# Block-diagonal stacked keys: shifted score products on all 128 rows, with three key sets and a shorter lead

## The chip, the cores and the metric

The kernel runs on the 8 cores of one Trainium2 chip, one launch. A core owns one quarter (512 queries) of one of the two batches and has its whole batch (2048 rows) as input. The metric is the device time in microseconds of the slowest core.

## What is computed

A block of two layers, each followed by a layer norm: linear attention with a feed-forward part, then softmax attention with a mixture of experts. The change touches the softmax attention alone:

```python
Q = (hs @ q_w + q_b).reshape(B, S, H, HD).transpose(0, 2, 1, 3)
K = (hs @ k_w + k_b).reshape(B, S, H, KPH).transpose(0, 2, 1, 3)
V = (hs @ v_w + v_b).reshape(B, S, H, KPH).transpose(0, 2, 1, 3)
scores = jnp.einsum('bhsk,bhtk->bhst', Q[..., :KPH], K) / math.sqrt(KPH)
attn = jax.nn.softmax(scores, axis=-1)
ao = jnp.einsum('bhst,bhtv->bhsv', attn, V)
```

There are H = 16 heads with KPH = 8 columns each, S = 2048 keys, and 512 queries on a core.

## The kernel before

Three stages follow each other: `linear_attention_stage` (to about 530 us), `softmax_attention_stage` (to about 892 us) and `experts_stage`.

The first stage leaves, for every head, queries and keys split in a high and a low part in DRAM. Three pairs of parts (high·high, low·high, high·low) stacked on each other make 24 rows (RAW_ROWS), so one product with 24 rows in the sum gives a score in nearly full precision. Eight more rows of the key stack hold the constant -1; two of them face two rows of the query stack that receive the query's largest score (high and low part), so that a product over 26 rows gives the score less its maximum, the shifted score. A stack has RG = 32 rows. In SBUF there are four of them above each other (GROUPS = 4): `qs` holds the same query stack four times, `ks` holds the keys 0 to 511 on the first 32 rows, 512 to 1023 on the next, and so on. `SETS` heads are held at a time.

For each head TensorE does four kinds of work, all issued in one order that is written out by hand (the last loop of the `tensor` block):

- **raw**, L1327: queries of one tile on 128 partitions, 512 keys in a row; two of these products (a unit) fill 1024 columns of PSUM, and VectorE takes their maximum (L1252). 8 units a head, two PSUM slots.
- **turn**, L1337: the maxima of a head are turned into a row; VectorE (L1259) finishes them, GpSimd splits them (L1230, L1232), and SyncE writes them into the rows of `qs` with 8 DMAs (`load_shift`, L1170).
- **shifted**, L1371: 128 keys on the partitions, 512 queries in a row, 16 of them a head, into three PSUM banks; ScalarE takes the exponential (L1306) into `pt`.
- **weigh**, L1385: four products, one for each of four key tiles, on four column groups of 32; each is two matmul records in the trace, since it is in full fp32. Four of these groups of 8 records finish a head; ScalarE takes them out (L1299) and `sum_parts` (L1347) adds the column groups.

A quad is one pass of that loop: four shifted products, two raw units, one weigh group. Raw units run ahead of the shifted products by `LEAD` units (14). A turn stands behind the second raw unit of the following head, and the first shifted product of a head waits for that head's `load_shift`:

```python
if c == 0:
    pe.wait_ge(shift_ld[h % 2], (h // 2 + 1) * SHIFT_LD)
```

SyncE's queue holds the loads of stacks, of experts' weights (one expert at a time, two places in `w_in`), of the expert constants, and the 8 DMAs of each `load_shift`, in program order. GpSimd splits the experts' weights between two splits of maxima.

Of the kernel before, what the change touches and what calls it, by code (L numbers as in the profile page):

```python
# [1024 lines left out]
VM = 32  # L1025
PARTIALS = P // VM
QUADS = KEY_TILES // PARTIALS
SETS = 4
FOUR = 4
PT = 10  # L1030
SHIFT_BANKS = 3

K_ROWS, Q_ROWS = (0, 1, 0), (0, 0, 1)
STACKED = len(K_ROWS)
RAW_ROWS = STACKED * KPH
LEAD = UNITS + 6

# [64 lines left out]
def softmax_attention_stage(nc, a, scratch, w1, w2, ec):  # L1102
# [4 lines left out]
    with ctx:  # L1107
# [7 lines left out]
            return ctx.enter_context(nc.semaphore(name))  # L1115

        qs = sb("qs", [P, SETS, ST], F32R)
        ks = sb("ks", [P, SETS, ST], F32R)
        v_all = sb("v_all", [P, KEY_TILES, H, VW])
        w_in = sb("w_in", [P, 2, FOUR, 512])  # L1120
        v_in = w_in[:, 1, :, :].rearrange("p i (c n) -> p (i c) n", n=LAT)
        pt = sb("pt", [P, PT, ST])
        tops = sb("tops", [P, 2, 2, NT])
        top = sb("top", [NT, 2, P])
        top_rows = sb("top_rows", [NT, 2, 2, P], F32R)
        av_out = sb("av_out", [P, 2, ST])
        pick = sb("pick", [P, VW])
        sums = sb("sums", [P, H, NT, VW])
        ao_rows = w_in[:, (E - 2) % 2, 0, :].rearrange("p (t h d) -> p t h d", t=NT, h=H)
        shares = sb("shares", [P, H, NT, 1])  # L1130

        S1 = [ps(f"raw{i}", [P, 1024]) for i in range(2)]
# [3 lines left out]

        stack_ld = [sem(f"stack_ld{h}") for h in range(H)]
        shift_ld = [sem(f"shift_ld{i}") for i in range(2)]
        w_ld = [sem(f"b_w_ld{i}") for i in range(2)]
        w_split = sem("w_split")  # L1140
        picked, av_clear = sem("picked"), sem("av_clear")
        v_ld, v_set = sem("v_ld"), sem("v_set")
        slot_full, slot_taken = sem("slot_full"), sem("slot_taken")
# [5 lines left out]
        STACK_LD = 16 * 2  # L1149
        SHIFT_LD = 16 * 2 * GROUPS  # L1150
        UNIT_SPLITS = 2 * FOUR

        @block.sync
        def _(sp):
            def load_stack(h):

                if h >= SETS:
                    sp.wait_ge(shifted_full, (h - SETS + 1) * KEY_TILES)
                sp.dma_start(qs[:, h % SETS, :].bitcast(F32), scratch["q"][h].rearrange("j d s -> (j d) s")
                             .rearrange("(o r) s -> o r s", o=1).broadcast_to([GROUPS, RG, ST])).then_inc(stack_ld[h], 16)  # L1160
                sp.dma_start(ks[:, h % SETS, :].bitcast(F32), scratch["k"][h].rearrange("j d (g s) -> g (j d) s", g=GROUPS))\
                  .then_inc(stack_ld[h], 16)

# [9 lines left out]
            def load_weights(e):  # L1173

                if e >= 2:
                    sp.wait_ge(w_split, (e - 1) * UNIT_SPLITS)
                elif e == 1:
                    sp.wait_ge(v_set, 2)
                sp.dma_start(w_in[:, e % 2, 0:2, :], a["L0_ffn_w1"][e].rearrange("(c p) n -> p c n", p=P)).then_inc(w_ld[e % 2], 16)
                sp.dma_start(w_in[:, e % 2, 2:4, :].rearrange("p i (j d) -> p (i j) d", d=D),  # L1180
                             a["L0_ffn_w2"][e].rearrange("(j p) d -> p j d", p=P)).then_inc(w_ld[e % 2], 16)

            load_stack(0)
            sp.dma_start(v_in, scratch["v"]).then_inc(v_ld, 16)
            for h in range(1, SETS):
                load_stack(h)
            load_weights(0)
            load_expert_constants(sp, a, ec)
            load_weights(1)
            for h in range(H):  # L1190
                load_shift(h)
                if h + SETS - 1 < H and h:
                    load_stack(h + SETS - 1)
                if h >= 2 and h % 2 == 0 and h // 2 + 1 < E:
                    load_weights(h // 2 + 1)

        @block.gpsimd
        def _(pool):
            pool.memset(v_all[:, :, :, :], 1.0).then_inc(v_set, 1)
            pool.memset(ec.ident[:, :], 0.0).then_inc(ec.made, 1)  # L1200
            pool.wait_ge(ec.made, 1)
            pool.affine_select(out=ec.ident[:, :], in_=ec.ident[:, :], compare_op=ALU.not_equal, fill=1.0, base=0,
                               pattern=[[-1, P]], channel_multiplier=1).then_inc(ec.made, 1)
            pool.wait_ge(v_set, 1)
            pool.wait_ge(v_ld, 16)
            pool.tensor_copy(v_all[:, :, :, 0:KPH].rearrange("p c h d -> p (c h) d"),
                             v_in.rearrange("p c (h d) -> p (c h) d", d=KPH)).then_inc(v_set, 1)
            pool.memset(pick[:, :], 0.0).then_inc(picked, 1)
            for q in range(PARTIALS):
                pool.wait_ge(picked, q + 1)  # L1210
                pool.affine_select(out=pick[:, :], in_=pick[:, :], compare_op=ALU.not_equal, fill=1.0, base=-q * VM,
                                   pattern=[[-1, VW]], channel_multiplier=1).then_inc(picked, 1)

            def split_weights(n):

                e, u = divmod(n, FOUR)
                if u == 0:
                    pool.wait_ge(w_ld[e % 2], 32 * (e // 2 + 1))
                w = w1[:, e, u, :, :] if u < 2 else w2[:, e, u - 2, :, :]
                pool.tensor_copy(w[:, 0, :], w_in[:, e % 2, u, :]).then_inc(w_split, 1)  # L1220
                pool.wait_ge(w_split, n * 2 + 1)
                pool.tensor_tensor(w[:, 1, :], w_in[:, e % 2, u, :], w[:, 0, :], ALU.subtract).then_inc(w_split, 1)
# [12 lines left out]
            for h in range(H):  # L1235
                split_tops(h)
                upto = min(E * FOUR, (h + 1) * E * FOUR // (H - 1))
                for n in range(done, upto):
                    split_weights(n)
                done = upto  # L1240
            make_expert_constants(pool, ec)

        @block.vector
        def _(v):
            v.memset(AV[:, :], 0.0).then_inc(av_clear, 1)

            def maxima(h, u):
# [34 lines left out]
            take_rows(H - 1)  # L1282
            take_sums(H - 3)
            take_sums(H - 2)
            v.wait_ge(w_split, (E - 1) * UNIT_SPLITS)
# [8 lines left out]
        def _(s):  # L1294
# [6 lines left out]
            for r in range(H * KEY_TILES):  # L1301
                s.wait_ge(shifted_full, r + 1)

                if r >= PT:
                    s.wait_ge(av_quad, (r - PT) // PARTIALS + 1)
                s.activation(pt[:, r % PT, :], S2[r % SHIFT_BANKS][:, :], ACT.Exp, scale=KPH ** -0.5).then_inc(exp_done, 1)  # L1306
# [5 lines left out]
        def _(pe):  # L1312
# [5 lines left out]
            def raw(h, u):  # L1318
# [5 lines left out]
                for part in range(2):  # L1324
                    g = 2 * half + part
                    rows = slice(g * RG, g * RG + RAW_ROWS)
                    last = pe.matmul(into[:, part * 512:(part + 1) * 512], qs[rows, h % SETS, tile * P:(tile + 1) * P],  # L1327
                                     ks[rows, h % SETS, :], start=True, stop=True)
                last.then_inc(slot_full, 1)

            def turn_tops(h):
# [29 lines left out]
            def shifted(r):  # L1361
                if r >= H * KEY_TILES:
                    return
                h, c = divmod(r, KEY_TILES)
                i, g = divmod(c, GROUPS)
# [27 lines left out]
            for k in range(H * QUADS):  # L1393
# [337 lines left out]
```

## Time and profile before

| | us |
|---|---|
| median of 3 runs | 1009.63 |
| lowest and highest | 1008.81, 1010.93 |
| the profiled execution | 1006.48 |
| its span on the slowest core (core 0) | 1004.7 |
| spans of the eight cores | 998.2 to 1004.7 |

Over the whole span TensorE is busy for 884.5 us (88%), VectorE 503.1 us, ScalarE 352.8 us and GpSimd 137.1 us. The profile also gives the TensorE clock that was granted, as a share of full speed. Full speed is 2.4 GHz; the clock has two levels, so 0.50 in a stretch means 1.2 GHz throughout. A row such as `PE ... x8` of the timeline merges eight like instructions that follow each other, and the bracket behind it says how long the engine was idle and what it waited for.

### The profile page before, as it was taken

The numbers are of one execution on the slowest core, as the hardware profiler recorded it, in microseconds if no ns is written. First come the engines' busy times: TensorE is split into PE (matmuls) and PEld (weight loads), VectorE is DVE, ScalarE is ACT, GpSimd is POOL, SyncE is SP. The second block draws the span as 40 slices with busy tenths as digits, with TensorE's granted clock in tenths as the row PEclk, the third lists the DMA queues.
The fourth block names the chain that finished last, engine by engine and source line by source line (L and its number), as shares of the span: only waits on it lengthen the run. The fifth ranks groups of instructions, "written<-read, shape, count | busy, mean of one in ns | idle before, by whom it ended". The sixth has DMA issues, their size and how long they took to land. (4 is left out here: it accounts for less than half of the span.)

```text
span 1004.7 us, 13699 instructions; the slowest of 8 cores (998.2 to 1004.7 us)
## 1 busy us (share of the span) xinstructions
PE 884.5 (88%) x5440; PEld 609.3 (61%) x5440; DVE 503.1 (50%) x939; ACT 352.8 (35%) x604; POOL 137.1 (14%) x179
## 2 busy tenths in 40 slices
PE   2999999999999999999871278999998989989997
PEld 1788888888888888898760022232232223248796
DVE  5645555545555464544443445545555555036556
ACT  1812355124442253422210044444445444522221
POOL 2450110002000010000102111311321222000000
PEclk9999999999999999999975555555555555559999
DMA  7410010000100001000005412032032020000000
GB/s 218 113 55 1 1 43 1 1 1 22 64 1 1 2 32 32 2 1 1 14 31 155 91 59 71 22 77 69 25 74 69 28 65 2 1 1 1 1 1 22
DMA packets 31168, 36.92 MB, mean 37 GB/s; under 512 B 12536, under 2 KB 19968, under 8 KB 30848
## 3 DMA queue, kind: packets, MB, share of 16 engines
q1 hardware_dynamic: 27568, 29.15, 10.4%
q0 software_dynamic: 1872, 6.82, 2.2%
q8 instruction: 43, 0.70, 0.3%
q10 hardware_dynamic: 1664, 0.07, 0.1%
q14 instruction: 21, 0.17, 0.1%
HBM read 28.96 MB, written 6.82 MB: 36 GB/s over the span
## 5 line engine op out<-in xcount | busy, mean ns | idle before, releaser
L1252 DVE TENSOR_REDUCE tops<-raw 128x1 f32<-128x1024 f32 x128 | 154.1, 1222 | 149.9 <-PE raw L1327 148.4
L1306 ACT ACTIVATE pt<-shifted 128x512 f32<-128x512 f32 x256 | 135.4, 599 | 184.2 <-PE shifted L1371 184.2
L1371 PE MATMUL shifted<-qs,ks 26*128 26x512 f32 x256 | 126.6, 779 | 45.0 <-DMA qs<-top_rows 31.7
L1371 PEld LDWEIGHTS shifted<-qs,ks 26*128 26x128 f32 x256 | 48.6, 285 | 181.0 <-issue 82.9
L1327 PE MATMUL raw<-ks,qs 24*128 24x512 f32 x256 | 100.1, 758 | 25.0 <-DMA ks<-k_parts 17.9
L1385 PE MATMUL av<-pt,v_all 128*9 128x512 f32 x512 | 120.5, 1034 | 0.0
L847 PE MATMUL num_den<-vt,work 128*128 128x65 f32 x512 | 71.2, 262 | 0.0
L847 PEld LDWEIGHTS num_den<-vt,work 128*128 128x128 f32 x512 | 67.3, 192 | 0.0
L1327 PEld LDWEIGHTS raw<-ks,qs 24*128 24x128 f32 x256 | 38.4, 291 | 37.8 <-DVE tops L1252 18.8
L737 PE MATMUL upd<-wo,work 128*128 128x256 f32 x256 | 58.0, 379 | 0.8 <-ACT work L661 0.8
L844 PE MATMUL num_den<-state,qT 128*128 128x130 f32 x256 | 55.4, 298 | 1.1 <-ACT work L680 1.1
L737 PEld LDWEIGHTS upd<-wo,work 128*128 128x128 f32 x256 | 47.6, 190 | 8.2 <-issue 1.4
L399 DVE TENSOR_TENSOR work<-kq,causal 128x512 f32<-128x512 f32 x64 | 41.1, 683 | 21.0 <-PE kq L808 21.0
L779 PE MATMUL acc<-wv,feat_parts 128*128 128x512 f32 x192 | 50.9, 403 | 0.0
L1668 PE MATMUL h<-w,h 128*128 128x256 f32 x384 | 47.9, 285 | 2.4 <-DVE moe L1558 2.4
L1668 PEld LDWEIGHTS h<-w,h 128*128 128x128 f32 x384 | 47.6, 193 | 3.4 <-DVE h L1502 2.8
L1642 PE MATMUL h<-mla_parts,w 128*128 128x512 f32 x192 | 48.0, 406 | 0.1
L680 ACT ACTIVATE work<-turn 128x512 f32<-128x512 f32 x32 | 19.1, 598 | 79.7 <-PE turn L725 79.7
L1620 ACT ACTIVATE gelu<-h,b 128x512 f32<-128x512 f32 x32 | 22.0, 688 | 63.8 <-PE h L1642 62.0
L656 ACT ACTIVATE vt<-acc 128x512 f32<-128x512 f32 x32 | 19.1, 596 | 71.5 <-PE acc L779 71.4
L419 DVE TENSOR_SCALAR den<-num_den 128x8 f32<-128x8 f32 x32 | 5.3, 167 | 74.7 <-PE num_den L847 74.4
L1642 PEld LDWEIGHTS h<-mla_parts,w 128*128 128x128 f32 x192 | 36.6, 194 | 9.3 <-ACT gelu L1620 0.5
(193 smaller groups left out, 1389.3 us busy)
## 6 DMA issues: line engine op xcount, KB each, us to landing
w_in<-in_L_ffn_w SPq DMA_DIRECT2D x16, 512.0 KB, 9.3
qs<-q_parts SPq DMA_DIRECT2D x16, 256.0 KB
ks<-k_parts SPq DMA_DIRECT2D x16, 256.0 KB
k_parts<-parts SPq DMA_DIRECT2D x12, 256.0 KB, 3.0
x<-in_x POOLq DMA_DIRECT2D x4, 512.0 KB, 4.5
x<-in_L_attn_Wf POOLq DMA_DIRECT2D x4, 512.0 KB, 4.4
qs<-top_rows SPq DMA_DIRECT2D x128, 2.0 KB
x_norm<-in_x POOLq DMA_DIRECT2D x3, 512.0 KB, 5.2
```

What stands on the lines that cost most here:

```text
L399: v.tensor_tensor(att[:, 8 * (q // 2) + q % 2:8 * (q // 2) + 8:2, :], KQ[q % 2][:, :].rearrange("p (h s) -> p h s", h=4), causal[:, :].rea ...
L737: last = pe.matmul(dst, lhs(c), rhs(c), start=(c == 0), stop=(c == chunks - 1))
L779: last = pe.matmul(A[half][:, :], feat_parts[:, i, c, ch * P:(ch + 1) * P], wv[:, j, c, half * 512:half * 512 + 512], start=(c == 0 and i ...
L844: pe.matmul(into, qT[:, pair, ch * P:(ch + 1) * P], state[:, pair, :, :].rearrange("p o w -> p (o w)"), start=True, stop=False)
L847: last = pe.matmul(into[:, o * (DH + 1):(o + 1) * (DH + 1)], att[:, 2 * pair + o, :], vt[:, 2 * pair + o, :], start=False, stop=(o == 1))
L1252: v.tensor_reduce(tops[:, h % 2, half, tile:tile + 1], S1[n % 2][:, :], axis=AX.X, op=ALU.max).then_inc(slot_taken, 1)
L1306: s.activation(pt[:, r % PT, :], S2[r % SHIFT_BANKS][:, :], ACT.Exp, scale=KPH ** -0.5).then_inc(exp_done, 1)
L1327: last = pe.matmul(into[:, part * 512:(part + 1) * 512], qs[rows, h % SETS, tile * P:(tile + 1) * P], ks[rows, h % SETS, :], start=True, s ...
L1371: pe.matmul(S2[r % SHIFT_BANKS][:, :], ks[rows, h % SETS, i * P:(i + 1) * P], qs[rows, h % SETS, :], start=True, stop=True).then_inc(shift ...
L1385: last = pe.matmul(AV[q * VM:q * VM + VW, :], v_all[:, q * (T // GROUPS // P) + quad, h, :], pt[:, r % PT, :], start=(quad == 0), stop=(qu ...
L1642: last = pe.matmul(A[j % 2][:, :], w1[:, e, c, w, j * P:(j + 1) * P], mla_parts[:, m, c, :], start=(c == 0 and i == 0), stop=(c == DC - 1 ...
L1668: last = pe.matmul(H2[t][:, 0:D], h1[:, e % 2, h, j, t * P:(t + 1) * P], w2[:, e, j // 2, w, (j % 2) * D:(j % 2 + 1) * D], start=(j == 0 a ...
```

## The change

`ks` becomes four times as wide: a set is 128 rows by all 2048 keys. Each group of 512 keys still stands on its own 32 rows, in its own 512 columns; everything else of the set is zero and stays zero, set once at the start of the stage by VectorE (set 0) and GpSimd (sets 1 and 2). A shifted product now reads all 128 rows of 128 columns of `ks` and all 128 rows of `qs`; the three groups with zeros add nothing. Raw products still read 24 rows of one group.

To make room, there are three sets in place of four, 8 buffers of exponentials in place of 10, the experts' weights come in pieces of 128x512 into three places, and the values are loaded into the last four `pt` buffers. The lead is 12 raw units in place of 14. Keys are loaded with four DMAs a head, and the load of the second head's stack waits for the first's to land. The key tiles of a weigh group are now four neighbours.

```diff
-SETS = 4
+SETS = 3
 FOUR = 4
-PT = 10
+PT = 8
+W_SLOTS = 3
+W_PER_HEAD = 3
...
-LEAD = UNITS + 6
+LEAD = UNITS + 4
...
-        ks = sb("ks", [P, SETS, ST], F32R)
+        ks = sb("ks", [P, SETS, T], F32R)
...
-        w_in = sb("w_in", [P, 2, FOUR, 512])
-        v_in = w_in[:, 1, :, :].rearrange("p i (c n) -> p (i c) n", n=LAT)
+        w_in = sb("w_in", [P, W_SLOTS, 512])
         pt = sb("pt", [P, PT, ST])
+        v_in = pt[:, PT - FOUR:PT, :].rearrange("p i (c n) -> p (i c) n", n=LAT)
...
                 if h >= SETS:
                     sp.wait_ge(shifted_full, (h - SETS + 1) * KEY_TILES)
+                else:
+                    sp.wait_ge(k_clear, h + 1)
...
-                sp.dma_start(ks[:, h % SETS, :].bitcast(F32), scratch["k"][h].rearrange("j d (g s) -> g (j d) s", g=GROUPS))\
-                  .then_inc(stack_ld[h], 16)
+                for g in range(GROUPS):
+                    cols = slice(g * ST, (g + 1) * ST)
+                    sp.dma_start(ks[g * RG:(g + 1) * RG, h % SETS, cols].bitcast(F32),
+                                 scratch["k"][h].rearrange("j d t -> (j d) t")[:, cols]).then_inc(stack_ld[h], 16)
...
             load_stack(0)
+            sp.wait_ge(stack_ld[0], STACK_LD)
+            load_stack(1)
             sp.dma_start(v_in, scratch["v"]).then_inc(v_ld, 16)
-            for h in range(1, SETS):
+            for h in range(2, SETS):
                 load_stack(h)
-            load_weights(0)
+            for n in range(W_SLOTS):
+                load_weights(n)
             load_expert_constants(sp, a, ec)
-            load_weights(1)
+            n = W_SLOTS
...
         @block.gpsimd
         def _(pool):
+            for i in range(1, SETS):
+                pool.wait_ge(k_clear, i)
+                pool.memset(ks[:, i, :].bitcast(F32), 0.0).then_inc(k_clear, 1)
             pool.memset(v_all[:, :, :, :], 1.0).then_inc(v_set, 1)
...
         @block.vector
         def _(v):
+            v.memset(ks[:, 0, :].bitcast(F32), 0.0).then_inc(k_clear, 1)
             v.memset(AV[:, :], 0.0).then_inc(av_clear, 1)
...
                     last = pe.matmul(into[:, part * 512:(part + 1) * 512], qs[rows, h % SETS, tile * P:(tile + 1) * P],
-                                     ks[rows, h % SETS, :], start=True, stop=True)
+                                     ks[rows, h % SETS, g * ST:(g + 1) * ST], start=True, stop=True)
...
-                rows = slice(g * RG, g * RG + RAW_ROWS + 2)
-                pe.matmul(S2[r % SHIFT_BANKS][:, :], ks[rows, h % SETS, i * P:(i + 1) * P], qs[rows, h % SETS, :],
+                pe.matmul(S2[r % SHIFT_BANKS][:, :], ks[:, h % SETS, c * P:(c + 1) * P], qs[:, h % SETS, :],
                           start=True, stop=True).then_inc(shifted_full, 1)
...
-                    last = pe.matmul(AV[q * VM:q * VM + VW, :], v_all[:, q * (T // GROUPS // P) + quad, h, :],
+                    last = pe.matmul(AV[q * VM:q * VM + VW, :], v_all[:, quad * PARTIALS + q, h, :],
                                      pt[:, r % PT, :], start=(quad == 0), stop=(quad == QUADS - 1))
...
             weigh(H * QUADS - 1)
+            for i in range(LEAD + 2 * H * QUADS, (H + 1) * UNITS + SUMMED_AFTER):
+                ahead(i)
             sum_parts(H - 1)
```

The order on TensorE from the turn of one head to the first shifted product of the next. Before, from the raw unit ahead of the turn (L1337); the last row is that first shifted product, which waits for the DMAs:

```order
L1327 MATMUL raw<-ks,qs 128x512 x2
L1337 MATMUL raw<-c_ident,tops 4x128 x2
L1371 MATMUL shifted<-qs,ks 128x512 x2
L1327 MATMUL raw<-ks,qs 128x512 x2
L1371 MATMUL shifted<-qs,ks 128x512
L1385 MATMUL av<-pt,v_all 9x512 x4
L1371 MATMUL shifted<-qs,ks 128x512
L1327 MATMUL raw<-ks,qs 128x512 x2
L1371 MATMUL shifted<-qs,ks 128x512 x2
L1327 MATMUL raw<-ks,qs 128x512 x2
L1371 MATMUL shifted<-qs,ks 128x512
L1385 MATMUL av<-pt,v_all 9x512 x4
```

Now, for the same piece, with the first shifted product of the next head as its last row:

```order
L1344 MATMUL raw<-ks,qs 128x512 x2
L1354 MATMUL raw<-c_ident,tops 4x128 x2
L1386 MATMUL shifted<-qs,ks 128x512 x2
L1344 MATMUL raw<-ks,qs 128x512 x2
L1386 MATMUL shifted<-qs,ks 128x512
L1400 MATMUL av<-pt,v_all 9x512 x4
L1386 MATMUL shifted<-qs,ks 128x512
```

Two weigh groups stood between a turn and the shifted product that needs its result; one stands there now. The quad that left this piece stands ahead of the turn.

SyncE's queue at the start of the stage, before, up to the first `load_shift`:

```order
L1159 DMA qs<-q_parts 128x1x512
L1161 DMA ks<-k_parts 128x1x512
L1184 DMA w_in<-v_scratch 128x2048
...
L1179 DMA w_in<-in_L_ffn_w 128x2x512
L1180 DMA w_in<-in_L_ffn_w 128x4x256
L1082 DMA ow<-in_L_ffn_o_w 128x256
...
L1090 DMA rb<-in_L_ffn_router_b 128x8 x4
L1179 DMA w_in<-in_L_ffn_w 128x2x512 [waits v_set]
L1180 DMA w_in<-in_L_ffn_w 128x4x256
L1170 DMA qs<-top_rows 1x4x128 [waits rows_ready]
```

And now:

```order
L1163 DMA qs<-q_parts 128x1x512 [waits k_clear]
L1167 DMA ks<-k_parts 32x512 x4
L1163 DMA qs<-q_parts 128x1x512 [waits k_clear,stack_ld0]
L1167 DMA ks<-k_parts 32x512 x4
L1194 DMA pt<-v_scratch 128x2048
L1163 DMA qs<-q_parts 128x1x512 [waits k_clear]
L1167 DMA ks<-k_parts 32x512 x4
L1186 DMA w_in<-in_L_ffn_w 128x512 x2
L1188 DMA w_in<-in_L_ffn_w 128x2x256
L1084 DMA ow<-in_L_ffn_o_w 128x256
...
L1176 DMA qs<-top_rows 1x4x128 [waits rows_ready]
```

The first load waits for the zeros, the second for the first's landing, and a load of 1 MB of weights ahead of the first `load_shift` became three pieces of 256 KB.

## Rows read from the trace of the kernel before

**Rows 1.** The page: span, and the granted clock in 40 slices.

```profile
span 1004.7 us, 13699 instructions; the slowest of 8 cores (998.2 to 1004.7 us)
...
PEclk9999999999999999999975555555555555559999
```

**Rows 2.** Windows, core 0: busy us (instructions), PEclk, DMA share, GB/s.

```profile
300.00:400.00 100.00, 99.93 (x762) 87.62 (x760) 52.37 (x120) 35.73 (x57) 5.73 (x5) 1.00 0.05 17
583.00:866.00 283.00, 259.25 (x1075) 82.86 (x1075) 145.49 (x142) 133.91 (x254) 65.90 (x93) 0.51 0.17 46
763.04:766.45 3.41, 3.41 (x18) 0.65 (x18) 1.48 (x2) 1.53 (x4) 3.11 (x6) 0.50 0.01 1
766.45:769.86 3.41, 1.57 (x12) 0.30 (x9) 2.10 (x2) 1.77 (x4) 1.27 (x1) 1.00 0.02 4
```

**Rows 3.** Timeline of PE, head boundary to head boundary: start, us, instruction [idle before].

```profile
693.30 0.79 PE L1371 MATMUL shifted<-qs,ks 26*128 26x512 f32 x1 [0.55 <-DMA qs<-top_rows]
693.30 0.79 PE L1327 MATMUL raw<-ks,qs 24*128 24x512 f32 x2
694.02 1.88 PE L1347 MATMUL raw<-pick,av_out 128*128 128x9 f32 x8
695.83 0.79 PE L1371 MATMUL shifted<-qs,ks 26*128 26x512 f32 x2
...
703.12 0.80 PE L1327 MATMUL raw<-ks,qs 24*128 24x512 f32 x2
703.85 0.59 PE L1337 MATMUL raw<-c_ident,tops 128*4 128x128 f32 x2
704.36 0.79 PE L1371 MATMUL shifted<-qs,ks 26*128 26x512 f32 x2
...
705.99 1.90 PE L1385 MATMUL av<-pt,v_all 128*9 128x512 f32 x8
707.82 0.79 PE L1371 MATMUL shifted<-qs,ks 26*128 26x512 f32 x1
...
707.83 1.21 PE L1371 MATMUL shifted<-qs,ks 26*128 26x512 f32 x2
...
709.30 0.79 PE L1371 MATMUL shifted<-qs,ks 26*128 26x512 f32 x1 [0.26 <-ACT pt L1306]
710.02 1.90 PE L1385 MATMUL av<-pt,v_all 128*9 128x512 f32 x8
712.47 0.79 PE L1371 MATMUL shifted<-qs,ks 26*128 26x512 f32 x1 [0.55 <-DMA qs<-top_rows]
```

**Rows 4.** Timeline of the other engines behind that turn.

```profile
703.99 1.23 DVE L1252 TENSOR_REDUCE tops<-raw 128x1 f32<-128x1024 f32 x1 [1.75 <-PE raw L1327]
705.13 0.40 DVE L1259 TENSOR_REDUCE top<-raw 4x128 f32<-4x256 f32 x1
705.60 0.28 POOL L1230 CAST top_rows<-top 4x128 fp32r<-4x128 f32 x1 [14.56 <-DVE top L1259]
706.43 4.95 SPq L1170 DMA_DIRECT2D qs<-top_rows  x8
```

**Rows 5.** Timeline of PE: first shifted product of heads 0 and 15, last weigh group.

```profile
582.95 0.80 PE L1371 MATMUL shifted<-qs,ks 26*128 26x512 f32 x3 [20.98 <-DMA qs<-top_rows]
...
865.80 0.79 PE L1371 MATMUL shifted<-qs,ks 26*128 26x512 f32 x1 [0.57 <-DMA qs<-top_rows]
...
885.04 1.90 PE L1385 MATMUL av<-pt,v_all 128*9 128x512 f32 x8
```

**Rows 6.** Timeline of the stage's start.

```profile
535.80 0.65 SPq L1159 DMA_DIRECT2D qs<-q_parts  x1
535.98 0.48 DVE L1245 MEMSET av<- 128x512 f32 x1 [7.50 <-PEq L63]
...
572.21 24.95 SPq L1170 DMA_DIRECT2D qs<-top_rows  x16
```

**Rows 7.** Timeline of PE in the stretch that Rows 2 show at full clock.

```profile
766.80 0.49 PE L1371 MATMUL shifted<-qs,ks 26*128 26x512 f32 x1 [0.25 <-ACT pt L1306]
767.23 1.05 PE L1385 MATMUL av<-pt,v_all 128*9 128x512 f32 x8
770.00 0.79 PE L1371 MATMUL shifted<-qs,ks 26*128 26x512 f32 x1 [1.73 <-DMA qs<-top_rows]
```

More of the change, by code:

```diff
@@ L1128, in softmax_attention_stage @@
         sums = sb("sums", [P, H, NT, VW])
-        ao_rows = w_in[:, (E - 2) % 2, 0, :].rearrange("p (t h d) -> p t h d", t=NT, h=H)
+        ao_rows = w_in[:, 0, :].rearrange("p (t h d) -> p t h d", t=NT, h=H)
         shares = sb("shares", [P, H, NT, 1])
@@ L1138, in softmax_attention_stage @@
         shift_ld = [sem(f"shift_ld{i}") for i in range(2)]
-        w_ld = [sem(f"b_w_ld{i}") for i in range(2)]
+        w_ld = [sem(f"b_w_ld{i}") for i in range(W_SLOTS)]
         w_split = sem("w_split")
@@ L1142, in softmax_attention_stage @@
         v_ld, v_set = sem("v_ld"), sem("v_set")
+        k_clear = sem("k_clear")
         slot_full, slot_taken = sem("slot_full"), sem("slot_taken")
@@ L1148, in softmax_attention_stage @@
         block = ctx.enter_context(nc.Block())
-        STACK_LD = 16 * 2
+        STACK_LD = 16 * (1 + GROUPS)
         SHIFT_LD = 16 * 2 * GROUPS
-        UNIT_SPLITS = 2 * FOUR
         @block.sync
@@ L1171, in load_shift, with load_weights @@
                                      top_rows[:, h % 2, i, :].bitcast(F32)).then_inc(shift_ld[h % 2], 16)
[L1173 to L1181, printed above, removed]
+            def load_weights(n):
+                if n >= W_SLOTS:
+                    sp.wait_ge(w_split, (n - W_SLOTS + 1) * 2)
+                e, u = divmod(n, FOUR)
+                place = w_in[:, n % W_SLOTS, :]
+                if u < 2:
+                    sp.dma_start(place, a["L0_ffn_w1"][e][u * P:(u + 1) * P, :]).then_inc(w_ld[n % W_SLOTS], 16)
+                else:
+                    sp.dma_start(place.rearrange("p (j d) -> p j d", d=D),
+                                 a["L0_ffn_w2"][e].rearrange("(j p) d -> p j d", p=P)[:, 2 * (u - 2):2 * (u - 1), :]).then_inc(w_ld[n % W_SLOTS], 16)
             load_stack(0)
+            sp.wait_ge(stack_ld[0], STACK_LD)
+            load_stack(1)
             sp.dma_start(v_in, scratch["v"]).then_inc(v_ld, 16)
-            for h in range(1, SETS):
+            for h in range(2, SETS):
                 load_stack(h)
-            load_weights(0)
+            for n in range(W_SLOTS):
+                load_weights(n)
             load_expert_constants(sp, a, ec)
-            load_weights(1)
+            n = W_SLOTS
             for h in range(H):
@@ L1193, in _ @@
                     load_stack(h + SETS - 1)
-                if h >= 2 and h % 2 == 0 and h // 2 + 1 < E:
-                    load_weights(h // 2 + 1)
+                while n < min(E * FOUR, W_PER_HEAD * (h + 2)):
+                    load_weights(n)
+                    n += 1
         @block.gpsimd
         def _(pool):
+            for i in range(1, SETS):
+                pool.wait_ge(k_clear, i)
+                pool.memset(ks[:, i, :].bitcast(F32), 0.0).then_inc(k_clear, 1)
             pool.memset(v_all[:, :, :, :], 1.0).then_inc(v_set, 1)
@@ L1216, in split_weights @@
                 e, u = divmod(n, FOUR)
-                if u == 0:
-                    pool.wait_ge(w_ld[e % 2], 32 * (e // 2 + 1))
+                pool.wait_ge(w_ld[n % W_SLOTS], 16 * (n // W_SLOTS + 1))
                 w = w1[:, e, u, :, :] if u < 2 else w2[:, e, u - 2, :, :]
-                pool.tensor_copy(w[:, 0, :], w_in[:, e % 2, u, :]).then_inc(w_split, 1)
+                pool.tensor_copy(w[:, 0, :], w_in[:, n % W_SLOTS, :]).then_inc(w_split, 1)
                 pool.wait_ge(w_split, n * 2 + 1)
-                pool.tensor_tensor(w[:, 1, :], w_in[:, e % 2, u, :], w[:, 0, :], ALU.subtract).then_inc(w_split, 1)
+                pool.tensor_tensor(w[:, 1, :], w_in[:, n % W_SLOTS, :], w[:, 0, :], ALU.subtract).then_inc(w_split, 1)
             def split_tops(h):
@@ L1236, in _ @@
                 split_tops(h)
-                upto = min(E * FOUR, (h + 1) * E * FOUR // (H - 1))
+                upto = min(E * FOUR, W_PER_HEAD * (h + 1))
                 for n in range(done, upto):
@@ L1284, in _ @@
             take_sums(H - 2)
-            v.wait_ge(w_split, (E - 1) * UNIT_SPLITS)
+            v.wait_ge(w_split, E * FOUR * 2)
             weigh_outputs(slice(0, H - 1), H - 1, 1)
@@ L1302, in _ @@
                 s.wait_ge(shifted_full, r + 1)
+                if r == PT - FOUR:
+                    s.wait_ge(v_set, 2)
                 if r >= PT:
@@ L1364, in shifted @@
                 h, c = divmod(r, KEY_TILES)
-                i, g = divmod(c, GROUPS)
                 if c == 0:
```

## The prediction

> **What bounds the kernel now.** I read the granted clock first. The first and last stages run at full clock, the softmax stage, in slices 22 to 36, at half [rows 1]. Then the windows: from 583 to 866 us TensorE is busy for 259 of 283 us at a clock of 0.51, VectorE for 145, ScalarE for 134 [rows 2]. So this stage is TensorE's, but not evenly: the timeline of one head shows where it stops. The first shifted product of each head waits 0.55 us for the DMAs that write its maximum [rows 3]. Heads begin 19.17 us apart (693.30 to 712.47), and this distance consists of two pieces in series:
>
> - From the head's first shifted product to the raw unit ahead of the next turn, 693.30 to 703.12, is 9.82 us. TensorE sets that.
> - From that raw unit to the next head's first shifted product, 703.12 to 712.47, is 9.35 us. This is a chain through other engines: raw unit, maximum on VectorE (1.23 us), the turned rows (0.40), the split on GpSimd, and then eight DMA issues on SyncE that take 4.95 us, with about 1.1 us to land [rows 4]. TensorE fills the time with two quads, and just fails to: hence the 0.55 us.
>
> Whatever TensorE does in the second piece is nearly free; whatever stands in the first is paid in full. The fifteen distances from head 0 to head 15 add up to 865.80 - 582.95 = 282.85 us [rows 5]. They are what I compute anew.
>
> **What the change moves into the first piece.** With a lead of 12 the turn stands two raw units, one quad, later; the shifted product that needs it stays where it was. The order shows one weigh group instead of two behind the turn. So the chain of 9.35 us now covers one quad less, and the first piece holds three quads instead of two. That alone is a quad per head: 4.03 us, from the weigh group at 705.99 to the one at 710.02 [rows 3].
>
> **What a shifted product costs on all rows.** Today it takes a group of 32 rows and shares the array: at 693.30 one shifted and two raw products, on groups of their own, start together and all take 0.79 us. Two shifted products that must follow each other cost 1.21 - 0.79 = 0.42 us more [rows 3]. On all 128 rows nothing shares with it, so 0.42 us is the least that each costs. Then there is the change of shape. A 24-row product followed by one on all rows: the turn starts 0.73 us after the raw unit (703.12 to 703.85); the sums start 0.72 us after the products on 32 rows (693.30 to 694.02); a weigh group starts 0.72 us after the shifted product (709.30 to 710.02). The engine waits for nothing else there, so a switch costs 0.30 us above the 0.42. No row shows an all-row product followed by a 24-row product of this type and size; the bounds are 0.42 (the switch is free) and 0.73. I take 0.72, since three switches between other shapes cost it and the weigh group also holds the next shape back beyond its own work. The order now alternates shifted, raw, shifted, weigh, so every quad has five such switches.
>
> The Trainium skill, "TensorE: Matmul & The Clock Gate", section "Why this matters for your kernels", speaks against this change: a product over 32 rows takes as long as one over 128, and small products gain by running side by side. It measures 3.07 for four row groups; as an estimate from that, four shifted products would cost 4 x 0.42 / 3.07 = 0.55 us today and 1.68 now, or 72 us over 64 quads. The rows agree on the direction, and they make the loss larger, because they hold the raw products and the switches too.
>
> **The new distance.** From a head's first shifted product to the raw unit ahead of the turn the new order has 13 shifted products, 6 raw units, 3 weigh groups and the sums. Three shifted products are followed by another one, 3 x 0.42 = 1.3; ten by another shape, 10 x 0.72 = 7.2; the raw units 6 x 0.73 = 4.4; the weigh groups 3 x 1.83 (705.99 to 707.82) = 5.5; the sums 1.81 (694.02 to 695.83). Together 20.1 us, and with the chain of 9.35 us 29.5 us, 10.3 more than now. Fifteen times that is 442 us. The first two distances have no sums, the first only two weigh groups, the last runs out of raw units: I take off 10 for these. 432 - 283 = **+149 us**. The chain keeps its DMAs, so TensorE stands still in each head for 9.35 - (0.73 + 0.51 + 0.42 + 0.72 + 0.73 + 0.72 + 1.83) = 3.7 us, where it was 0.55.
>
> **The clock.** The reason to expect a gain is that full rows bring the clock up. The first stage, with most products on 64 or 128 rows and busy for 99.9 of 100 us, has 1.00; this one, 92% busy, has 0.51 [rows 2]. Inside the stage core 0 rose to 1.00 once, at 766.45, after a stretch without a gap, and lost it at 769.86, while TensorE waited 1.73 us for the DMAs [rows 2, 7]. So the engine must be dense to rise and a wait brings it down. The change adds rows, but it takes density away: a switch of 0.3 us five times in a quad of 5 x 0.72 + 0.42 + 1.83 = 5.85 us, and 3.7 us of standing still per head, over twice the wait that ended the full clock. I expect half clock for nearly all of the stage, with a few lucky stretches: **-5 us**.
>
> **Smaller terms.** After the last head's first shifted product 21.1 us remain to the last weigh group's end [rows 5]; without raw units the shifted products queue at 0.42, but four exponentials a quad hold them: **-2**. At the start SyncE's first load waits for zeros on 2048 columns; VectorE clears 512 in 0.48 us, so some 1.9 us [rows 6]. Against that, SyncE has 250 KB less of weights ahead of the first `load_shift`, and the wait for the first stack to land delays the rest. Bounds -3 and +4; I take **+1**. At no cost: three more key DMAs a head (0.6 us each, in 15 us in which SyncE waits), weights in pieces (GpSimd is busy for 66 of 283 us [rows 2]), the zeros on GpSimd, and 8 buffers of exponentials (a buffer's weigh group stands ahead of the shifted product that would reuse it). If the stack for the head after next came late, a raw unit would wait; it is asked for three quads ahead.
>
> **The sum.** 149 - 5 - 2 + 1 = +143 on the profiled execution's 1006.5: 1149.5. The median of the runs shown lies 3.1 us above that execution; I predict 1153.
>
> **Rivals.**
> *The clock rises in part of each head.* For it: full rows in 16 products a head. Against: the pauses above. At full clock a shifted product gives way after 0.43 us and a weigh group after about 0.97 (1.05 less the 0.07 that overlap) [rows 7]; with 0.22 for half of 0.42 and 1.0 for the sums, the first piece is 3 x 0.22 + 16 x 0.43 + 3 x 0.97 + 1.0 = 11.5 us, not 20.1. Each head starts at half clock, because it stood still. With a third to two thirds of the piece at full clock a distance is 23.5 to 26.5: 65 to 110 us more, some 1090 to 1095.
> *The switch is free, the clock stays at half.* 19 x 0.42 + 3 x (1.83 + 0.3) + 1.8 = 16.2, and 25.5 with the chain: +95, about 1105.
> *Full clock nearly everywhere, with switches.* 11.5 + 9.0 = 20.5 a head, +20, the end 7 less: about 1022. The skill's same page, Part 1, says that throttled is the default and that activity releases it. By that rule alone the clock would be full even now, with TensorE 92% busy; the trace differs, with 0.51.
> *Faster.* This needs the full clock from the head's first product on, and free switches. Then VectorE decides, 7 maxima of 1.23, 8.6 us, and with a chain of 9.0 a head takes 17.6: -23, the end -7, about 980. It turns at 10.2 us for the first piece, or 3.4 us a quad; at full clock with switches it is 11.5.
>
> **How the numbers follow.** Forecast 0.48, clock in part 0.22, free switch 0.10, full clock with switches 0.11, faster 0.07, no change that can be told (0.2% is about what a measurement can tell) 0.02. The range leaves out the last three: 1060, below the clock rising for two thirds of a head, to 1170, where a start and a switch at their upper bounds end.
>
> **What would show it.** Right: distances of 27 to 30 us between heads' first shifted products; 3 to 5 us idle before each, on the DMAs; 0.7 us from a shifted product to a raw one; clock 0.5. Wrong: a clock near 1.00 from 583 us on, raw products that start less than 0.5 us after an all-row product at half clock, or an idle time before the first shifted product of a head of 1 us or less.

## The result and the profile after

The changed kernel took 1148.89 us in the median of four runs (1127.63 to 1189.99), the kernel before 1009.22 (1006.99 to 1010.93). In two of the four runs, 1165.85 and 1189.99, cores showed a lower granted clock than the rest; such runs lift the median and are left out of this ratio and of those below. The ratio is **1.1196 [1.1143, 1.1249]**, or some 1130 us. The profiled execution took 1127.63 us, 121.2 more than that of the kernel before.

The page of the changed kernel, span and granted clock in 40 slices, answers to [rows 1]:

```profile
span 1125.9 us, 13770 instructions; the slowest of 8 cores (1113.3 to 1125.9 us)
...
PEclk9999999999999999997556556555556556588999
```

The softmax stage fills more slices, and its clock hardly rose. Next the windows on core 7, the slowest, with the columns of [rows 2]: the stretch from the first shifted product of head 0 to that of head 15, then three single distances: one of the short kind, one of the usual kind, and the one behind it.

```profile
568.05:993.69 425.64, 355.60 (x1079) 125.36 (x1079) 149.29 (x144) 141.90 (x254) 63.87 (x91) 0.56 0.16 35
678.84:705.37 26.53, 20.75 (x74) 7.80 (x74) 10.21 (x10) 9.51 (x17) 6.17 (x8) 0.69 0.24 51
705.37:734.68 29.31, 25.51 (x74) 8.93 (x75) 10.31 (x10) 9.52 (x17) 6.18 (x8) 0.50 0.19 46
734.68:763.64 28.96, 23.18 (x74) 8.37 (x75) 10.31 (x10) 9.51 (x17) 6.17 (x8) 0.62 0.23 46
```

The fifteen distances sum to 425.64 us instead of 282.85 [rows 5]. TensorE is busy for 355.6 of them, 84%: it has more work and also stands still longer. VectorE and ScalarE have 149 and 142 us, about what they had. The timeline of PE over the usual one, 705.37 to 734.68, answers to [rows 3]:

```profile
705.37 0.79 PE L1386 MATMUL shifted<-qs,ks 128*128 128x512 f32 x1 [5.25 <-DMA qs<-top_rows]
706.10 0.79 PE L1344 MATMUL raw<-ks,qs 24*128 24x512 f32 x2
706.82 1.22 PE L1386 MATMUL shifted<-qs,ks 128*128 128x512 f32 x2
707.97 0.79 PE L1344 MATMUL raw<-ks,qs 24*128 24x512 f32 x2
708.69 0.80 PE L1386 MATMUL shifted<-qs,ks 128*128 128x512 f32 x1
709.42 1.90 PE L1400 MATMUL av<-pt,v_all 128*9 128x512 f32 x8
711.24 0.80 PE L1386 MATMUL shifted<-qs,ks 128*128 128x512 f32 x1
...
725.42 0.79 PE L1344 MATMUL raw<-ks,qs 24*128 24x512 f32 x2
726.14 0.59 PE L1354 MATMUL raw<-c_ident,tops 128*4 128x128 f32 x2
726.38 1.20 PE L1386 MATMUL shifted<-qs,ks 128*128 128x512 f32 x2
...
734.68 0.79 PE L1386 MATMUL shifted<-qs,ks 128*128 128x512 f32 x1 [3.80 <-DMA qs<-top_rows]
```

No shifted product starts together with a raw one any more. In [rows 3] the two began at the same moment, 693.30; here each begins 0.72 to 0.73 us after the other: 705.37, 706.10, 706.82. Two shifted products in a row cost 1.22 - 0.79 = 0.43 more, so 0.30 of the 0.73 belongs to the change between a product on all rows and one on 24. Turn to shifted, both on all rows, takes only 0.24 us (726.14 to 726.38). The first piece, from the head's first shifted product to the raw unit ahead of the turn, is 725.42 - 705.37 = 20.05 us, where it was 9.82. The chain behind it is 734.68 - 725.42 = 9.26, where it was 9.35, and the engine stands still for 3.80 us of it, on the DMAs that write the maximum.

What came back lies at the two ends. SyncE's timeline at the stage's start, before and after:

```profile
538.95 5.98 SPq L1159 DMA_DIRECT2D qs<-q_parts  x1
544.97 2.39 SPq L1161 DMA_DIRECT2D ks<-k_parts  x1
...
556.38 1.64 SPq L1082 DMA_DIRECT2D ow<-in_L_ffn_o_w  x1
```

```profile
541.14 0.56 SPq L1163 DMA_DIRECT2D qs<-q_parts  x1
...
548.56 0.56 SPq L1084 DMA_DIRECT2D ow<-in_L_ffn_o_w  x1
...
553.33 8.61 SPq L1092 DMA_DIRECT2D rb<-in_L_ffn_router_b  x4
561.98 5.00 SPq L1176 DMA_DIRECT2D qs<-top_rows  x8
```

Before, SyncE asked for 2 MB (two stacks and the values) in the 3.15 us from 535.80 [rows 6] to 538.95, and the stacks and weights behind them took it 1.2 to 6.0 us an issue; the like issues now take 0.4 to 0.6. The load of the maximum of head 0 is issued at 561.98 and not at 572.21 [rows 6]. In both kernels GpSimd had split that maximum earlier, at 559.07 before and 556.17 now: it waited 13.1 us for SyncE's queue before and 5.8 now, and the last thing ahead of it now is the 8.61 us of four small constants. And the tail on PE, behind the last head's first shifted product:

```profile
993.69 2.27 PE L1386 MATMUL shifted<-qs,ks 128*128 128x512 f32 x4 [5.44 <-DMA qs<-top_rows]
995.89 1.53 PE L1400 MATMUL av<-pt,v_all 128*9 128x512 f32 x8
...
999.55 1.04 PE L1400 MATMUL av<-pt,v_all 128*9 128x512 f32 x8
...
1002.14 1.04 PE L1400 MATMUL av<-pt,v_all 128*9 128x512 f32 x8
...
1004.73 2.07 PE L1400 MATMUL av<-pt,v_all 128*9 128x512 f32 x16
```

The raw products are over, and the clock rises: a weigh group takes 1.04 us instead of 1.90. From 993.69 to the last weigh group's end are 13.1 us, where it was 21.1 [rows 5].

### The profile page after: what moved, and what is told of

Same layout as the page of the kernel before. It is cut to its first block and busy times, and to the rows that moved or that the text cites. A ratio compares the mean times of both kernels' runs of the same rounds, so it can differ in the third digit from the quotient of the medians.

```text
span 1125.9 us, 13770 instructions; the slowest of 8 cores (1113.3 to 1125.9 us)
## 1 busy us (share of the span) xinstructions
PE 975.4 (87%) x5440; PEld 653.2 (58%) x5440; DVE 505.5 (45%) x940; ACT 361.4 (32%) x604; POOL 139.8 (12%) x181
## 3 DMA queue, kind: packets, MB, share of 16 engines
HBM read 28.96 MB, written 6.82 MB: 32 GB/s over the span
## 5 line engine op out<-in xcount | busy, mean ns | idle before, releaser
L1386 PE MATMUL shifted<-qs,ks 128*128 128x512 f32 x256 | 167.0, 707 | 81.3 <-DMA qs<-top_rows 80.8
L1323 ACT ACTIVATE pt<-shifted 128x512 f32<-128x512 f32 x256 | 143.3, 597 | 283.7 <-PE shifted L1386 283.7
L1386 PEld LDWEIGHTS shifted<-qs,ks 128*128 128x128 f32 x256 | 66.4, 288 | 219.8 <-DMA qs<-top_rows 102.8
L1344 PE MATMUL raw<-ks,qs 24*128 24x512 f32 x256 | 96.1, 758 | 24.2 <-DMA ks<-k_parts 17.4
L1400 PE MATMUL av<-pt,v_all 128*9 128x512 f32 x512 | 110.8, 955 | 0.0
L1344 PEld LDWEIGHTS raw<-ks,qs 24*128 24x128 f32 x256 | 34.9, 272 | 90.5 <-issue 54.1
L1244 POOL CAST top_rows<-top 4x128 fp32r<-4x128 f32 x16 | 4.5, 279 | 356.8 <-DVE top L1274 356.8
```

The lines of the kernel that those rows point to most:

```text
L1386: pe.matmul(S2[r % SHIFT_BANKS][:, :], ks[:, h % SETS, c * P:(c + 1) * P], qs[:, h % SETS, :], start=True, stop=True).then_inc(shifted_ful ...
L1400: last = pe.matmul(AV[q * VM:q * VM + VW, :], v_all[:, quad * PARTIALS + q, h, :], pt[:, r % PT, :], start=(quad == 0), stop=(quad == QUAD ...
```

## The experiments

Three questions: how the loss divides between lead and rows; why the clock stays at half; where the rest of the start went. Kernels of one group ran on the same chip, with the kernel before; the changed kernel was not run again with them, so a difference to it spans two series of runs.

**First group: the parts apart.** The kernel before had 1014.06 and 1017.29 us here, counted as for the ratio above. A ratio is given where the record has one; the other runs are read from their profiles.

The lead alone, in the kernel before (with the raw units that the shorter lead leaves over appended at the end):

```diff
-LEAD = UNITS + 6
+LEAD = UNITS + 4
...
+            for i in range(LEAD + 2 * H * QUADS, (H + 1) * UNITS + SUMMED_AFTER):
+                ahead(i)
```

> The kernel before with a lead of 12 raw units in place of 14 and nothing else (plus the loop at the end that issues the last sums). Theory (two causes: the shorter lead puts one quad into the piece ahead of the turn, and all-row products stand alone): the distance between heads' first shifted products grows from 19.17 us by one quad of 4.0 to 4.6 us to 23 or 24, TensorE stands about 4.4 us on the DMAs per head, and the whole takes 1060 to 1075 us. Rival A (the all-row products are the whole loss, the lead is covered): within 0.5% of the kernel before. Rival B (the lead is the whole loss): near 1130.

1074.07 us in the median. The window from head 0 to head 15 and the timeline of one head, on PE:

```profile
598.40:937.45 339.05, 259.90 (x1078) 80.81 (x1078) 146.78 (x144) 133.80 (x254) 65.77 (x93) 0.50 0.16 38
```

```profile
662.76 0.79 PE L1371 MATMUL shifted<-qs,ks 26*128 26x512 f32 x1 [4.59 <-DMA qs<-top_rows]
...
676.32 0.80 PE L1327 MATMUL raw<-ks,qs 24*128 24x512 f32 x2
...
685.67 0.79 PE L1371 MATMUL shifted<-qs,ks 26*128 26x512 f32 x1 [4.58 <-DMA qs<-top_rows]
```

Distances of 22.91 us, first piece 13.56 instead of 9.82, the chain unchanged at 9.35, 4.58 of it standing still, clock 0.50. That is +3.74 a head for the lead alone: the theory of two causes holds.

The rows alone, that is the changed kernel with the old lead:

```diff
-LEAD = UNITS + 4
+LEAD = UNITS + 6
```

> The changed kernel with the lead of 14 raw units put back, all else as changed. Theory: the chain of about 8.5 to 9.3 us behind a turn then covers two quads of 5.85 us, so the stand of 3.8 us per head goes; a distance is 25.5 us if the clock stays at half, 55 us less in all, about 1070; less if the clock, without the pause, stays at full for longer: then the chain again decides, and distances of 17 to 20 us would give 960 to 1010. Rival A (lead covered, all-row products the whole loss): no change from about 1130.

1048.0 us, ratio 1.0318 [1.0225, 1.0411], between the two cases expected (1070, and 960 to 1010): with its lead back the change still loses, but some 80 us less (profiled executions 1044.5 against 1127.6). Distances lie between 17.4 and 24.6 us, the pause between 0 and 2.85, and the clock of the stage is 0.67 instead of 0.56. So the lead acts on the clock too; that it does so by the pause is likely and not shown by this run alone.

The changed kernel with shifted products on 26 rows again, everything else left (three sets, zeros, lead 12):

```diff
-pe.matmul(S2[r % SHIFT_BANKS][:, :], ks[:, h % SETS, c * P:(c + 1) * P], qs[:, h % SETS, :],
+i, g = divmod(c, GROUPS)
+rows = slice(g * RG, g * RG + RAW_ROWS + 2)
+pe.matmul(S2[r % SHIFT_BANKS][:, :], ks[rows, h % SETS, g * ST + i * P:g * ST + (i + 1) * P], qs[rows, h % SETS, :],
...
-last = pe.matmul(AV[q * VM:q * VM + VW, :], v_all[:, quad * PARTIALS + q, h, :],
+last = pe.matmul(AV[q * VM:q * VM + VW, :], v_all[:, q * (T // GROUPS // P) + quad, h, :],
```

> The changed kernel with its sets, buffers, zeros, loads and lead of 12, but the shifted products read the 26 rows of their group again, in the old order of key tiles; the zeros are not read. Theory: the distances are those of the kernel before with a lead of 12 (23 to 24 us), and the start is 15 us shorter as in the changed kernel: 1045 to 1060 us. The difference to the changed kernel, 70 to 85 us, is what all-row products cost. Rival C (sets, loads or the eight buffers hold TensorE up): distances over 26 us, over 1100.

1073.54 us in the median, and 1062.2 and 1064.4 counted as above, a little over what was expected; distances of 22.87, the clock 0.50. That is the distance of the lead alone (22.91) to 0.04 us, so sets, buffers, weights in pieces and key DMAs together cost nothing within a head. From here to the change's 29.31 are +6.44 for the all-row products. Lead 3.74 and rows 6.44 make the 10.2 by which the distance grew.

The raw products on all 128 rows too (the zeros make them the same products), so that raw and shifted products have one shape:

```diff
-rows = slice(g * RG, g * RG + RAW_ROWS)
-last = pe.matmul(into[:, part * 512:(part + 1) * 512], qs[rows, h % SETS, tile * P:(tile + 1) * P],
-                 ks[rows, h % SETS, g * ST:(g + 1) * ST], start=True, stop=True)
+last = pe.matmul(into[:, part * 512:(part + 1) * 512], qs[:, h % SETS, tile * P:(tile + 1) * P],
+                 ks[:, h % SETS, g * ST:(g + 1) * ST], start=True, stop=True)
```

> The changed kernel, in which the raw products also read all 128 rows (the rows of -1 then add a constant of 8 to every raw score, which falls out with the maximum). Raw and shifted products then have one shape, and a quad has two switches instead of five, but the two raw products of a unit no longer run side by side. Theory (a change of shape costs 0.3 us): at half clock the piece ahead of the turn is 13 x 0.42 + 3 x 0.3 + 6 x 0.85 + 3 x 1.83 + 1.8 = 18.8 us, a distance 27.5; and as TensorE has fewer gaps, the clock rises for most of each head, distances of 19 to 23, in all 1030 to 1090. Rival (shape switches are free, the 0.72 us are the latency of a product): raw units cost 0.85 instead of 0.73, distances 30, 1140.

1040.07 us, some 90 less than the change, with more rows in every raw product, and still more than the kernel before. Window and timeline on PE:

```profile
580.89:902.55 321.66, 231.02 (x1078) 118.54 (x1079) 146.86 (x144) 139.77 (x254) 63.84 (x91) 0.87 0.20 46
```

```profile
728.37 0.79 PE L1385 MATMUL shifted<-qs,ks 128*128 128x512 f32 x1 [5.22 <-DMA qs<-top_rows]
...
729.82 1.05 PE L1385 MATMUL shifted<-qs,ks 128*128 128x512 f32 x2
730.67 1.05 PE L1343 MATMUL raw<-ks,qs 128*128 128x512 f32 x2
731.52 0.63 PE L1385 MATMUL shifted<-qs,ks 128*128 128x512 f32 x1
732.08 1.90 PE L1399 MATMUL av<-pt,v_all 128*9 128x512 f32 x8
...
737.26 1.04 PE L1399 MATMUL av<-pt,v_all 128*9 128x512 f32 x8
...
750.67 0.79 PE L1385 MATMUL shifted<-qs,ks 128*128 128x512 f32 x1 [5.21 <-DMA qs<-top_rows]
```

At half clock a pair now gives way after 0.85 us, twice 0.43 (729.82, 730.67, 731.52): the switch between raw and shifted products is gone, as the theory of the switch said and the theory of a long latency did not. The head rises to full clock on its way (weigh groups of 1.90 at 732.08 and 1.04 at 737.26), stands 5.21 us, and the next begins at half again. Clock 0.87.

**Second group: the pause and the lead.** The kernel before: 1012.54 us.

The kernel with raw products on all rows, with lead 14 (the edit of the second run):

> Raw products on all 128 rows as in e4_raw128, and the lead of 14 raw units. (The rows of -1 add 8 to every raw score, which falls out with the maximum.) Theory: at full clock a quad is 3.0 us, two of them cover 6 of the 9 us of the chain, so the stand of 5.2 us per head falls to 2 or 3; distances 17 to 18.5 us in place of 21.5, in all 975 to 1000. Rival (the 5 us stand is not the chain of the turn but the load of a stack, which the longer lead makes later): distances of 21 or more, 1030 or more.

995.76 us, ratio 0.9826 [0.9807, 0.9845], as expected in the total; distances of 18.2 to 19.9 are longer than the 17 to 18.5 expected, and 2.2 us of pause remain.

The kernel with raw products on all rows and lead 12, with a shorter chain: the maximum is written only into one row group, against rows of -1 that stand there for all 2048 keys, so that two DMAs a head do what eight did:

```diff
-SHIFT_LD = 16 * 2 * GROUPS
+SHIFT_LD = 16 * 2
...
+n = RG if g == 0 else RAW_ROWS
-sp.dma_start(ks[g * RG:(g + 1) * RG, h % SETS, cols].bitcast(F32),
+sp.dma_start(ks[g * RG:g * RG + n, h % SETS, cols].bitcast(F32),
...
+if h < SETS:
+    sp.dma_start(ks[RAW_ROWS:RG, h, ST:T].bitcast(F32), scratch["k"][h, STACKED, :, ST:T]).then_inc(stack_ld[h], 16)
...
-for g in range(GROUPS):
+for g in range(1):
```

> Raw products on all rows, lead 12, and the maxima written to the rows of one group alone: the rows of -1 stand in the first group for all 2048 keys, and the other groups have zeros there, so a head needs two DMAs instead of eight. Theory: six issues of 0.62 us leave the chain behind a turn, so the stand per head falls from 5.2 to about 1.5 us and the distance from 21.5 by 3.7 or more, since with a shorter pause the clock can stay up: 14 to 17.5 us, in all 945 to 985. Rival (the landing decides, not the issues): distances of 20 or more.

946.28 us, ratio 0.9332 [0.9312, 0.9352]. Window and timeline on PE:

```profile
575.36:812.09 236.73, 204.39 (x1078) 103.87 (x1078) 145.66 (x144) 139.93 (x254) 64.26 (x91) 0.99 0.27 58
```

```profile
686.17 0.50 PE L1388 MATMUL shifted<-qs,ks 128*128 128x512 f32 x1 [1.56 <-DMA qs<-top_rows]
...
697.16 0.39 PE L1356 MATMUL raw<-c_ident,tops 128*4 128x128 f32 x2
...
702.13 0.50 PE L1388 MATMUL shifted<-qs,ks 128*128 128x512 f32 x1 [1.56 <-DMA qs<-top_rows]
```

As expected. Turn to next head is 4.97 us (697.16 to 702.13), the distance 15.96, and the clock 0.99 through a pause of 1.56 us in every head.

The same with lead 14:

> As e6_raw128_twodma, with the lead of 14. Theory: two quads of 3 us cover the chain of 5.5 us, TensorE does not stand still between heads, the clock stays at full, and distances are those of TensorE and VectorE, 12.5 to 14 us: 910 to 940. Rival (the third set comes late, raw units wait for the stack): distances of 15 to 18 us with a wait on the keys' DMAs, 950 to 990.

952.18 us, ratio 0.9371 [0.9326, 0.9416]. A miss: 910 to 940 was expected. With three sets and raw units this early the keys come late, as the rival said. The waits of PE between 600 and 820 us (total, times, longest) name it:

```profile
PE raw L1346 <- DMA ks<-k_parts: 14.9, 9, 3.3
```

The kernel before with a lead of 16, and nothing else touched:

```diff
-LEAD = UNITS + 6
+LEAD = UNITS + 8
```

> The kernel before with a lead of 16 raw units in place of 14 and nothing else. Theory: the lead is worth a quad per head as long as the chain is longer than the quads that cover it: three quads of 4.0 to 4.6 us cover 9.35 us, the wait for the DMAs goes, and the distance falls from 19.17 to what TensorE needs for four quads, a turn and the sums, 16 to 18.5 us: 15 to 45 us less than the kernel before. The clock stays at half. Rival (four quads already take 18.6 us and the wait of 0.55 is all there is to gain): 5 to 10 us less.

996.83 us, ratio 0.9842 [0.9824, 0.986], as expected. Distances of 18.26, and no head waits for its maximum. A window of four heads without a pause on the DMAs:

```profile
660.00:740.00 80.00, 77.27 (x326) 24.42 (x330) 44.77 (x45) 40.60 (x78) 21.94 (x30) 0.50 0.28 67
```

TensorE is busy for 97% of these 80 us, and the clock is 0.50. So it is not the pause alone that holds the kernel before at half clock.

**Third group.** The kernel before: 1013.27 us.

The kernel before with the second expert's weights asked for behind the first maximum:

```diff
-load_weights(1)
...
+if h == 0:
+    load_weights(1)
```

> The kernel before, in which the load of the second expert's weights (1 MB) stands behind the first load_shift instead of ahead of it; nothing else. Theory: of the 11 us by which the changed kernel's first shifted product comes earlier after the stage's start, 4 to 6 are that its eight small DMAs no longer land behind this megabyte, and the rest is the shorter backlog of the loads ahead of them: first shifted product 5 to 6 us earlier, the whole 0.4 to 0.6% faster. Rival (all of it is the backlog): no change within 0.1%.

1010.69 us, ratio 0.9963 [0.994, 0.9985]: 3.7 us, where 4 to 6 were expected. From the first maximum's issue to its use are now 6.7 us (578.28 to 584.95 on the slowest core), before 10.7 (572.21 to 582.95 [rows 5, 6]). That is what the megabyte just ahead of it cost.

The changed kernel with two maximum DMAs and raw products still on 24 rows:

> The changed kernel (raw products on 24 rows, lead 12) with two DMAs instead of eight per load_shift, as in e6_raw128_twodma. Theory: the chain loses 3.7 us, so the stand of 3.8 us per head at half clock goes to nearly nothing; the five switches of shape per quad stay, so the clock goes up only in part: distances 17 to 26 us, on the mean 22 to 25, the whole 1040 to 1075, some 90 to 120 above e6_raw128_twodma. Rival (the pause alone keeps the clock down, the switches do not matter): full clock as in e6, distances near 17, 960 to 980.

1051.15 us, over 100 more than the kernel that differs from it in the rows of the raw products only. Window and timeline on PE:

```profile
575.60:916.56 340.96, 325.30 (x1078) 114.67 (x1078) 148.42 (x144) 141.57 (x254) 64.18 (x91) 0.62 0.18 40
```

```profile
707.58 1.04 PE L1403 MATMUL av<-pt,v_all 128*9 128x512 f32 x8
710.20 0.51 PE L1389 MATMUL shifted<-qs,ks 128*128 128x512 f32 x1 [1.58 <-DMA qs<-top_rows]
...
712.35 0.79 PE L1347 MATMUL raw<-ks,qs 24*128 24x512 f32 x2
713.08 0.79 PE L1389 MATMUL shifted<-qs,ks 128*128 128x512 f32 x1
713.80 1.90 PE L1403 MATMUL av<-pt,v_all 128*9 128x512 f32 x8
```

Here the clock is full up to the pause (1.04 for the weigh group), the pause is 1.58 us, and behind it the clock is half (1.90). With a pause of 1.56 us in every head the kernel with raw products on all rows stayed at 0.99. This is no single case. The eight cores of this run have 58 such pauses inside the stage that begin at full clock, 1.53 to 1.61 us long, and behind every one the weigh group takes 1.90; with raw products on all rows there are 112, of 1.48 to 1.58 us, and behind every one it takes 1.05 or less.

The last pause of a core is longer, 1.73 to 1.77 us, and no raw products follow it. There this kernel keeps its full clock on all eight cores, and the one with raw products on all rows loses it on four. One core of each, this kernel first:

```profile
916.56 0.98 PE L1389 MATMUL shifted<-qs,ks 128*128 128x512 f32 x3 [1.77 <-DMA qs<-top_rows]
...
918.18 1.05 PE L1403 MATMUL av<-pt,v_all 128*9 128x512 f32 x8
```

```profile
812.09 0.96 PE L1388 MATMUL shifted<-qs,ks 128*128 128x512 f32 x3 [1.77 <-DMA qs<-top_rows]
...
814.00 1.90 PE L1402 MATMUL av<-pt,v_all 128*9 128x512 f32 x8
```

So the length of a pause doesn't decide by itself, and at 1.73 to 1.77 us the same order of work goes either way.

All rows, two DMAs, lead 13:

```diff
-LEAD = UNITS + 4
+LEAD = UNITS + 5
```

> As e6_raw128_twodma, with a lead of 13: the turn stands half a quad earlier, and the next stack is needed half a quad later than with 14. Theory: the pause of 1.55 us per head goes and raw units do not wait for keys, distances 14 to 14.8, 920 to 935 us. Rival (keys late, as with the lead of 14): distances over 15.5, no gain over e6.

**932.39 us (930.65 to 933.63), ratio 0.9189 [0.9159, 0.922]**, faster than both kernels. Distances of 14.94 us, a little over the 14 to 14.8 expected, no pause of PE on the maximum:

```profile
580.93:800.95 220.02, 205.65 (x1077) 104.83 (x1077) 144.27 (x143) 137.04 (x254) 64.59 (x91) 0.99 0.28 62
```

## Why the prediction was right, and where it was off

The call, slower by over a tenth, was right, and so was the likeliest case: half clock, with switches. The predicted 1153 lies some 23 us above the 1130 that the ratio gives; that it lies within 5 us of the median, 1148.89, is luck.

- **The distance.** Predicted 20.1 + 9.35 = 29.5 us at half clock; measured 20.05 + 9.26 = 29.31. The quad that the lead moves was put at 4.03 and measured 3.74 by itself; the all-row products at the other 6.3, and measured 6.44.
- **The switch.** I took 0.72, between bounds of 0.42 and 0.73, from three switches between other shapes. The rows show 0.72 to 0.73 both ways, and the raw products on all rows show it go to 0.43. The one place where I took a switch too many, turn to shifted (0.51, measured 0.24), lay in the second piece and only lengthened the pause: 3.80 where I had 3.7. The Trainium skill, "TensorEngine Tiling (Array Packing)", section "Key Properties", says that a change of tiling mode drains the engine; the rows agree, and put 0.30 us on it here at half clock.
- **The clock.** Predicted half with lucky stretches worth 5 us, so 427 for the fifteen distances; measured 425.64 on core 7. Six of them have a clock of 0.62 to 0.69 and the other nine 0.50. Four of the six are 26.5 to 27.3 us long, and the first of all is 24.85 at half clock, because it holds fewer products; the other ten are 29.0 to 30.4. Two distances with 0.62 gained 0.3 us at most: they are 28.96 (734.68 to 763.64 above) and 29.02 us, since most of their full clock fell where the chain decides. On the other cores the sum is 412.8 to 422.6, so a little more luck than I gave. The rival of a clock in part of each head came true in some of the heads; my price for it, 1090 to 1095, is only the middle of its own 65 to 110 us.
- **My reason for the clock was only half of it.** I said that the engine must be dense to rise and that a wait brings it down. The pause does bring it down: with raw products on all rows and 5.2 us of pause it falls in every head shown, and with 1.56 us it doesn't. But the kernel before with no pause on the maximum, 97% busy, has 0.50, and a pause of 1.58 us ended the full clock with raw products on 24 rows where 1.56 us did not with 128. So what the products take of the array, or the switches between them, counts as well. The runs don't separate these two, since each that put a product on all rows also changed the number of switches.
- **The start was mis-sized: +1, bounds -3 and +4; measured 568.05 - 582.95 = -14.9.** I priced the zeros rightly (1.9; the 128x2048 memset took 1.76) and took the smaller loads for a trifle. There I misread the order: ahead of the first `load_shift` stood two loads of 1 MB of weights and not one, so 0.75 MB in place of 2 MB is 1.25 MB less, where I counted 250 KB, and one stack of 0.5 MB is gone as well. Of the 14.9, 4.5 lie ahead of the first raw product (541.17 against 545.64) and differ from core to core with the stage before; 10.4 lie between it and the first shifted product. Across cores that stretch was 34.8 to 40.0 us and is 26.8 to 30.3. It has two parts: 5.8 us until SyncE issues the first maximum (26.57 against 20.81), and 4.7 from there to its use (10.74 against 6.07). Taking the second megabyte from ahead of the first maximum gave 3.7 us by itself (1.5 to 6.1 by its interval), in the second part; the first part I lay to SyncE's shorter issues by its rows alone, since no run had fewer stacks only.
- **The tail was mis-sized: -2, measured 13.1 - 21.1 = -8.0.** I let four exponentials hold a quad near its old length. They do hold it, but the clock rose, with only all-row products, sums and weigh groups left, and so a quad takes 2.59 us (999.55 to 1002.14) and not 4.03 [rows 3].

The sum on the profiled executions is 142.8 - 14.9 - 8.0 + 1.3 elsewhere = 121.2 us, where I had 143. The error of 22 is start (16) and tail (6).

The rival on the other side, faster, asked for full clock from a head's first product on and free switches, and priced a head at 17.6 us. That world exists two edits further on: with the raw products on all rows as well, and a shorter chain, the switches are gone, the clock is 0.99, and a head takes 15.96 or, with lead 13, 14.94.

## What to carry to other kernels

At half clock small products on row groups of their own were worth their concurrency here (22.87 us a head against 29.31), and mixing them with products on the whole array loses that and pays a switch at every change of shape (0.30 us, five times a quad). Change all such products of a stage to one shape or none, and look at the granted clock after each: here the half change cost 12%, the full one alone still lost (1040 against 1014 to 1017 us), and the full one with the pause in each head taken away gained 8%. Before a step is moved nearer to its use, measure the chain between them (9.35 us here) and count what TensorE can do meanwhile.

## What the hardware showed that I had not expected

- A full clock outlived a pause of 1.56 us in every head (0.99 in the window) when raw and shifted products took 128 rows, and was gone behind a pause of 1.58 us, and of 1.73 us in the kernel before [rows 7], when some took 24 or 26.
- TensorE busy for 97% of 80 us with products on 24 and 26 rows beside weigh groups stayed at 0.50. The Trainium skill, "TensorE: Matmul & The Clock Gate", Part 1, has activity release the throttle; this row differs if activity is taken as busy time.
- Issuing the load of one query stack took SyncE 0.65 us at 535.80 [rows 6] and 5.98 us at 538.95, behind 2 MB asked for in between; in the changed kernel, which asks for them over a longer time, the same load took 0.53 to 0.65 us. That what is outstanding makes the difference is read from these rows; no run tested it by itself.
